# One PSUM sum for split-off blocks, their tile numbers read in sevens, and written-out attention rounds

## What was changed

The low half's product uses a copy of the split-off blocks that VectorE makes once per aggregation, scaled by 1/2048. TensorE then sums both halves in the same PSUM area, and VectorE has one addition per block. TensorE waits for that copy before the first product. `parts` gets two more columns of zeros behind the low half, so that the low product is as wide as the high one where the counts are kept. Tile numbers are read seven at a time (7, 7, 7, 6) in place of nine. The ten looped attention rounds are written out on TensorE, ScalarE and VectorE.

```diff
-X_HIGH, X_LOW, X_END = 0, D + 2, 2 * D + 2
+X_HIGH, X_LOW, X_END = 0, D + 2, 2 * D + 4
...
+            dve.memset(parts[:, :, X_LOW + D:X_END], 0.0)
...
-    spill = sb("spilled", [P, SPILL, P], F16)
+    spill, spill_low = sb("spilled", [P, SPILL, P], F16), sb("spilled_low", [P, SPILL, P], F16)
...
-    FIVE = 9
+    FEW = 7
...
-        for s in range(0, SPILL, FIVE):
-            at = loaded(k, mybir.EngineType.PE, T.spill[0:1, of, s:s + FIVE], 0, NT - 1)
-            for j in range(FIVE):
+        pe.wait_ge(halved, 1)
+        for s in range(0, SPILL, FEW):
+            at = loaded(k, mybir.EngineType.PE, T.spill[0:1, of, s:min(s + FEW, SPILL)], 0, NT - 1)
+            for j in range(len(at)):
                 n = s + j
                 pe.wait_ge(kept, n + 1)
-                for v in range(2):
-                    mm = product(po[:, n % OUT, :, :], v, spill[:, n, :], at[j], True, True)
-                mm.then_inc(summed, 1)
+                pe.matmul(po[:, n % OUT, 0, 0:D + ones], spill_low[:, n, :], parts[:, ds(at[j], 1), X_LOW:X_LOW + D + ones],
+                          start=True, stop=False)
+                pe.matmul(po[:, n % OUT, 0, 0:D + ones], spill[:, n, :], parts[:, ds(at[j], 1), X_HIGH:D + ones],
+                          start=False, stop=True).then_inc(summed, 1)
...
+        def add_high(n, into):
+            dve.tensor_tensor(into[:, :, 0:D + ones], into[:, :, 0:D + ones], po[:, n % OUT, 0:1, 0:D + ones], ALU.add)
+            dve.drain().then_inc(kept, 1)
+
         def add(n, into):
             dve.wait_ge(summed, n + 1)
             dve.scalar_tensor_tensor(out=into[:, :, 0:D], in0=po[:, n % OUT, 1:2, 0:D], scalar=1.0 / LOW_UP,
                                      in1=into[:, :, 0:D], op0=ALU.mult, op1=ALU.add)
             dve.drain()
-            dve.tensor_tensor(into[:, :, 0:D + ones], into[:, :, 0:D + ones], po[:, n % OUT, 0:1, 0:D + ones], ALU.add)
-            dve.drain().then_inc(kept, 1)
-        for s in range(0, SPILL, FIVE):
-            at = loaded(k, mybir.EngineType.DVE, T.spill[0:1, into, s:s + FIVE], 0, NT - 1)
-            for j in range(FIVE):
-                add(s + j, acc[:, ds(at[j], 1), :])
+            add_high(n, into)
+        dve.wait_ge(sgot, 16)
+        dve.tensor_scalar(spill_low[:], spill[:], 1.0 / LOW_UP, None, ALU.mult)
+        dve.drain().then_inc(halved, 1)
+        for s in range(0, SPILL, FEW):
+            at = loaded(k, mybir.EngineType.DVE, T.spill[0:1, into, s:min(s + FEW, SPILL)], 0, NT - 1)
+            for j in range(len(at)):
+                dve.wait_ge(summed, s + j + 1)
+                add_high(s + j, acc[:, ds(at[j], 1), :])
...
-            with pe.Fori(0, ASTEPS - 1) as i:
+            for i in range(ASTEPS - 1):
                 body(i, False)
             body(ASTEPS - 1, True)
...
-            with act.Fori(0, ASTEPS - 1) as i:
+            for i in range(ASTEPS - 1):
                 body(i, False)
             body(ASTEPS - 1, True)
...
-            with dve.Fori(0, ASTEPS - 1) as i:
+            for i in range(ASTEPS - 1):
                 body(i, False)
             body(ASTEPS - 1, True)
```

More of the change, by code:

```diff
@@ L732, in lower @@
             act.wait_ge(kept, t + 1 + banks)
-            act.activation(parts[:, ds(t, 1), X_LOW:X_END], rest[h][:], ACT.Copy, scale=LOW_UP).then_inc(lowered, 1)
+            act.activation(parts[:, ds(t, 1), X_LOW:X_LOW + D], rest[h][:], ACT.Copy, scale=LOW_UP).then_inc(lowered, 1)
         if parts is not None:
@@ L894, in start @@
             dve.memset(self.parts[:, :, D:X_LOW], 1.0)
+            dve.memset(self.parts[:, :, X_LOW + D:X_END], 0.0)
         if self.hyper is not None:
@@ L981, in lower @@
             act.wait_ge(self.kept, t + 1)
-            act.activation(self.parts[:, t:t + 1, X_LOW:X_END], self.rest[t % 2][:], ACT.Copy,
+            act.activation(self.parts[:, t:t + 1, X_LOW:X_LOW + D], self.rest[t % 2][:], ACT.Copy,
                            scale=LOW_UP).then_inc(self.lowered, 1)
@@ L1540, in dense_aggregate @@
     sgot = k.dma_sem("dense_spilled")
-    summed, kept = k.sem("dense_summed"), k.sem("dense_kept")
+    summed, kept, halved = k.sem("dense_summed"), k.sem("dense_kept"), k.sem("dense_halved")
     into, of = side, 1 - side
-    FIVE = 9
+    FEW = 7
     if flipped is not None:
@@ L1699, in finish @@
         dve.drain()
-        dve.tensor_scalar(parts[:, t:t + 1, X_LOW:X_END], rest[h][:], LOW_UP, None, ALU.mult)
+        dve.tensor_scalar(parts[:, t:t + 1, X_LOW:X_LOW + D], rest[h][:], LOW_UP, None, ALU.mult)
     return finish
```

## What the kernel has to compute

```python
# L0 graph layer: attention over the edges
e = leaky(attn_src[:, src_idx] + attn_dst[:, dst_idx]) * edge_weight
e_exp = jnp.exp(e - jnp.max(e))
denom = segment_sum(e_exp.T, dst_idx)
out = segment_sum(h[:, src_idx] * (e_exp / (denom[:, dst_idx] + 1e-10))[..., None], dst_idx)
...
# L2 graph layer: one sum over the edges
out = segment_sum((x @ W.T + b)[col], row)
...
# L3 graph layer: two convolutions, each with two sums over the edges and two divisions by counts
m = segment_sum((x @ W)[src], dst) * Binv[:, None]
out = segment_sum(m[dst], src) * Dinv[:, None] + b
```

## Where the time went without the edit

| | |
|---|---|
| median of three runs | 5164.54 us (5162.67 to 5164.88) |
| profiled execution: its time, and the span in the trace | 5164.91 us, 5163.1 us |
| PE busy | 3686.8 us (71%) |
| DVE busy | 2399.2 us (46%) |
| ACT busy | 1353.4 us (26%) |
| POOL busy | 1729.3 us (33%) |

### Profiler output for the unedited kernel

The page is one execution under the profiler, slowest core; times in us unless marked ns, Lnnn a source line. Parts: engine busy times, 40 slices in busy tenths (PEclk is TensorE's granted clock), DMA queues, the critical chain, the costliest instruction groups (busy, mean ns, idle before and its releaser), DMA issues. The chain is left out here.

```text
span 5163.1 us, 79964 instructions
## 1 busy us (share of the span) xinstructions
PE 3686.8 (71%) x22693; PEld 2857.0 (55%) x22694; DVE 2399.2 (46%) x7724; ACT 1353.4 (26%) x3470; POOL 1729.3 (33%) x1822
## 2 busy tenths in 40 slices
PE   4410077774499998443666659879899877977998
PEld 2310045551378864332445557659688666856877
DVE  6930066665522110998555541344222454554672
ACT  0000255550122223455333323224222200100122
POOL 4777677770777720000777710000000000001010
PEclk6555577875599999555787769769899988988999
DMA  2000144340100013111555510037100033323400
GB/s 99 21 3 3 47 107 107 106 103 10 38 4 3 3 72 136 50 61 63 148 148 148 140 24 13 2 105 216 47 0 0 2 109 106 122 94 103 131 36 25
DMA packets 307156, 356.07 MB, mean 69 GB/s; under 512 B 224240, under 2 KB 255302, under 8 KB 305408
## 3 DMA queue, kind: packets, MB, share of 16 engines
q1 hardware_dynamic: 237312, 233.68, 14.2%
q0 software_dynamic: 69632, 119.86, 9.2%
HBM read 273.77 MB, written 100.96 MB: 73 GB/s over the span
## 5 line engine op out<-in xcount | busy, mean ns | idle before, releaser
L1028 POOL DMA_INDIRECT rows<-table,meta_src x440 | 416.1, 946 | 731.0 <-PEq L1099 597.3
L416 POOL DMA_INDIRECT slots_src<-meta_dst,row_src x440 | 432.3, 983 | 258.5 <-issue 133.8
L2193 PEld LDWEIGHTS ph<-yT,w 128*128 128x128 f32 x4048 | 489.4, 193 | 41.6 <-issue 32.5
L2193 PE MATMUL ph<-yT,w 128*128 (+1 forms) x4048 | 504.8, 278 | 7.8 <-ACTq L2224 4.4
L2240 ACT ACTIVATE h<-ph,b 128x128 f32<-128x128 f32 x1000 | 285.8, 368 | 704.4 <-PE pm L2198 610.8
L1028 POOL DMA_INDIRECT rows<-table,meta_dst x440 | 416.1, 946 | 147.5 <-issue 118.8
L416 POOL DMA_INDIRECT slots_dst<-pay,row_dst x416 | 401.0, 964 | 186.8 <-issue 126.5
L2271 DVE TENSOR_TENSOR hm<-h,pm 128x512 f32<-128x512 f32 x200 | 137.5, 688 | 632.7 <-ACT h L2240 632.7
L1576 PE MATMUL po<-parts,block 128*128 128x256 f16 (+1 forms) x3750 | 417.9, 273 | 1.1 <-DVEq L1655 1.1
L2213 PE MATMUL po<-w,hm 128*128 128x256 f32 x1600 | 398.8, 392 | 0.9 <-DVE hm L2271 0.9
L1093 PE MATMUL pacc<-rows,oh 128*128 128x256 f32 x880 | 301.8, 495 | 131.5 <-ACT oh L1121 68.6
(11 more groups left out here) (430 smaller groups left out, 5871.2 us busy)
## 6 DMA issues: line engine op xcount, KB each, us to landing
block<-cells_src SPq DMA_DIRECT2D x75, 800.0 KB, 4.4
block<-cells_dst SPq DMA_DIRECT2D x50, 800.0 KB, 4.3
table<-row SPq DMA_DIRECT2D x25, 896.0 KB, 3.6
segments<-stage SPq DMA_DIRECT2D x163, 128.0 KB, 1.7
cells_src<-segments SPq DMA_DIRECT2D x652, 32.0 KB
cells_dst<-turned SPq DMA_DIRECT2D x25, 800.0 KB, 5.4
w<-in_f_w SPq DMA_DIRECT2D x4, 2048.0 KB, 9.6
rows<-table,meta_dst POOLq DMA_INDIRECT x440
```

Of the source, the lines that this page charges most:

```text
L416: pool.indirect_dma_start(out=S.slots, out_offset=bass.IndirectOffsetOnAxis(ap=S.row[:, c:c + 1], axis=0), in_=pay[:, c, :], in_offset=Non ...
L1028: pool.indirect_dma_start(out=rows[:, slot, :], out_offset=None, in_=table, in_offset=bass.IndirectOffsetOnAxis(ap=idx[:, n, field:field + ...
L2193: mm = pe.matmul(ph[g % 2][:, j, :], w1[:, c, n * P:(n + 1) * P], k.yT[:, c, ds(t * P, P)], start=(c == 0), stop=(c == KC - 1))
```

## A guess before measuring

VectorE was taken to pace the split-off blocks, GpSimd's gathers the attention. Per aggregation, 11.4 us saved less a 2.5 us later start left about 9 us, 44 us over five: 5120 us, range 5106 to 5138.

## Timing with the edit

Run time went down by 0.73%.

The kernel takes 5126.52 us (median of 4 runs, 5125.29 to 5127.32) against 5164.22 us before (4 runs): ratio 0.9927, 95% interval 0.9915 to 0.9939. It is faster by 37.7 us.

A forecast was written before the change was run, and what follows sets the result against it.

The forecast's parts named there:

- VectorE sets the pace, and a block will take 0.65 us: Split-off blocks: with one addition a block takes VectorE 0.65 us, so 23 blocks take 15.0 us.
- wake-up: Between the split-off blocks' last addition and the first main product: a last wait of 0.5 us.
- Three reads of seven numbers, 1.65 us each: VectorE's tile-number reads in the split-off blocks: three of seven, 1.65 us each scaled from nine, 5.0 us together.
- The copy makes the first addition 2.5 us later: Start of each aggregation: the low-weight copy follows the memset, likely 1.7 us, at most 2.9; first addition 2.5 us later.
- About 9 us in each of the five aggregations: Split-off blocks: 11.4 us saved against a 2.5 us later start, about 9 us per aggregation, 44 us in all.
- The written-out attention rounds are worth nothing: Attention: writing out the rounds takes branches off engines that wait for gathered rows; counted as nothing.
- The way to the other side, instruction fetches that slow the gathers: Attention: fetches sharing DMA engines add 0.15 us to each of 440 gathers, 66 us, ending at 5187; slower given 0.03.

## Looking back

### Why the prediction was right, and where one step missed

The change made the kernel faster by 37.7 us (5164.22 to 5126.52 us). The main cause is the single addition per split-off block: VectorE, which sets the pace of these blocks, starts one every 0.65 us instead of every 1.15 us, and this shortens four of the five aggregations by 8.9 to 10.0 us each. The prediction was a gain of 44 us, to 5120 us.

- *VectorE sets the pace, and a block will take 0.65 us.* Held: the additions start 0.65 us apart, and from the first addition to the main blocks of the second aggregation pass 20.41 us, forecast 20.5, before 31.86. In this stretch lie 24 additions and not the 23 of the forecast: 23 steps, and 0.60 us from the last one's start, where 0.5 us was put down as a wake-up. The first aggregation, with two pairs of PSUM areas where the second has four, is nearly held by TensorE as well: there every second step is about 0.70 us, and VectorE's idle time 0.28 in place of 0.23 us.
- *Three reads of seven numbers, 1.65 us each.* Held for two of them: in the second aggregation each cost 1.65 to 1.66 us above the usual 0.23 us; the last one is of six and cost 1.43 us. With reads of nine put back and the single addition kept, a read cost 2.09 us and the kernel took 5122.74 us. So the smaller pieces are no source of the gain.
- *The copy makes the first addition 2.5 us later.* Nearly so in four aggregations: 1.95 to 2.27 us. The copy itself takes 1.06 us; 1.7 us had been put down as likely, with no row that showed what 16-bit numbers do to it.
- *About 9 us in each of the five aggregations.* This is the step that failed: four gained 10.0, 9.2, 9.9 and 8.9 us, the fifth 0.8. There the new copy meets an addition of 13.67 us on GpSimd, which overlapped the memset and the additions before without harm. The copy is shown as 9.90 us and ends 0.91 us after GpSimd. With GpSimd's addition held back until the copy is made, the copy takes 1.06 us and the aggregation is 8.87 us shorter; the kernel took 5114.05 us, and the five aggregations gained 47.5 us in sum. The prediction's sum counted the copy by its width and didn't ask what runs beside it. The time still fell into the range because the range was wider than this miss and the other four gained 9.5 us in the mean, a little more than forecast.
- *The written-out attention rounds are worth nothing.* Held: alone they gave 5162.9 us against 5164.14 us, ratio 0.9997 with an interval of 0.9988 to 1.0007; with the loops put back the changed kernel took 5123.76 us. In the changed kernel the gathers stay at 946 ns busy and 147.3 us of idle time in sum, before 147.5 us.
- *The way to the other side, instruction fetches that slow the gathers.* It did not occur: packets of the two instruction queues rose from 212 to 240, and the gathers kept their pace.

What the collision is, the Trainium skill explains in the page "SBUF — State Buffer", section "Who interferes with whom": a VectorE instruction in a two-port mode and a GpSimd instruction exclude each other for the whole length of the one that came first, and a scalar operation on one tensor in SBUF can run in that mode. The trace agrees: a copy that takes 1.06 us alone ended 0.91 us after GpSimd's addition (the ends shown for GpSimd are rough), and was short again when it no longer met it. That VectorE waited for ports, rather than for something else that GpSimd held, no run here shows by itself.

### What to carry to other kernels

Where two engines hand blocks to and fro, find which one's period sets the pace and move work off that one: scaling an operand once lets TensorE do the sum in PSUM and takes an addition and a drain from every block. Before a new instruction is put into a stage, look at every engine in that stretch, also those that are off the path; a copy of 1 us cost 9 us because another engine was in the middle of a long operation. Writing out loops on engines that wait for another one's gathers was worth nothing here.

### What the runs showed of the hardware

- The 16-bit copy of 128x3456 from SBUF to SBUF took 1.06 us, 0.31 ns per column, where the 32-bit memset of 128x6500 took 5.47 us, 0.84 ns per column. The Trainium skill's page "VectorE: DVE Perf Modes" names four elements per cycle as the top mode (section "Mode 4×_2P — both tricks at once") and, in the section on "The TRN2 errata", 0.96 GHz and a measured fixed part of about 150 cycles; (3456/4 + 150) cycles at 0.96 GHz are an estimate of 1.056 us from these figures. The trace's 1.06 us agrees.
- The copy was 8.84 us longer beside GpSimd's addition (9.90 against 1.06 us), while the memset of 5.47 us and, in the kernel before and where GpSimd's addition was held back, the additions of 0.42 us, which have one operand in PSUM, kept their lengths beside the same GpSimd instruction. Of these three forms of VectorE's instructions only the copy was harmed.
- Reading tile numbers into registers cost VectorE 1.43, 1.65 and 2.09 us for six, seven and nine numbers: a good 0.2 us for each, with no busy time in the profile. The idle time shows at the next addition, in the changed kernel under the name of TensorE.
